# The first part of a four-stage attention kernel reordered: masks and tokens on another queue, the cross products of decoder layer 1 behind its first tokens, extra turns of the identity

**Profiler page.** How to read it: one execution, slowest core, us unless ns; L and a number is a source line. 1 busy time by engine, 2 the same in 40 slices (tenths; PEclk the granted TensorE clock), 3 DMA queues, 4 the chain that set the end, 5 groups by cost and what they waited for, 6 DMA issues and landing times.

```text
span 1095.5 us, 21093 instructions
## 1 busy us (share of the span) xinstructions
PE 1031.6 (94%) x5452; PEld 653.8 (60%) x5452; DVE 726.6 (66%) x4492; ACT 778.8 (71%) x3465; POOL 391.6 (36%) x404
## 2 busy tenths in 40 slices
PE   5799999999999999999999999999999999999974
PEld 4656555666555666655666655656655566655543
DVE  3565788556778565677756588656678855677844
ACT  4485888566898567698666598666688756689831
POOL 4132543133443233343324354223344323344421
PEclk8899999999999999999999999999999999999997
DMA  8401100002300002300002200001300000000000
GB/s 236 130 5 52 34 1 1 1 1 78 85 1 2 1 1 78 86 1 1 1 1 78 66 21 1 1 1 39 103 22 1 1 1 1 21 0 1 2 0 23
DMA packets 31804, 32.42 MB, mean 30 GB/s; under 512 B 3982, under 2 KB 27710, under 8 KB 30910
## 3 DMA queue, kind: packets, MB, share of 16 engines
q1 hardware_dynamic: 31678, 31.00, 10.3%
HBM read 30.47 MB, written 0.52 MB: 28 GB/s over the span
## 4 chain that ended last, share of the span: by engine, by line
PE 82%; DVE 10%; issue 3%; ACT 2%; DMA 1%; SPq 1%; DVEq 1%; POOL 0%; ACTq 0%
PE sum L1034 24%; PE S L1002 22%; PE T L1014 11%; PE W L892 4%; PE W L800 4%; PE W L861 4%; PE W L783 3%; PE W L838 2%; DVE Pb L1415 2%; PE W L817 2%; PE W L856 2%; DVE XN L1269 1%; DVE stats L1258 1%; DVE X L1337 1%; DVE PT L1432 1%
## 5 line engine op out<-in xcount | busy, mean ns | idle before, releaser
L1207 ACT ACTIVATE Pb<-Pb,mn 128x128 f32<-128x128 f32 (+1 forms) x1536 | 560.7, 370 | 76.1 <-DVE mn L1415 75.9
L666 POOL TENSOR_TENSOR Pb<-Pb,rsum 128x512 f32<-128x512 f32 (+2 forms) x336 | 324.1, 968 | 608.8 <-DVE rsum L1423 608.3
L1207 ACT ACTIVATION_READ_ACCUMULATOR Pb<-Pb,mn 128x1 f32 x1536 | 292.6, 191 | 0.0
L1415 DVE CUSTOM_DVE_ANT_0 Pb<-S,late_bias 128x128 f32<-128x128 f32 x768 | 175.3, 285 | 129.9 <-PE S L1002 129.6
L1014 PEld LDWEIGHTS T<-ident,Pb 128*128 128x128 f32 (+2 forms) x1296 | 164.7, 146 | 154.7 <-issue 124.0
L1002 PE MATMUL S<-GV,XT 128*128 128x512 f32 x384 | 197.9, 603 | 1.4 <-DVE mn L1415 0.8
L1014 PE MATMUL T<-ident,Pb 128*128 128x128 f32 (+2 forms) x1296 | 196.6, 273 | 0.2 <-POOL Pb L666 0.2
L1034 PE MATMUL sum<-PT,GV 128*128 128x512 f32 x384 | 192.9, 594 | 0.0
L1432 DVE COPY PT<-T 128x512 f32<-128x512 f32 (+1 forms) x240 | 157.2, 655 | 47.6 <-PE T L1014 46.2
L1415 DVE CUSTOM_DVE_ANT_0 Pb<-S,cross_bias 128x77 f32<-128x77 f32 x768 | 132.4, 232 | 67.8 <-PE S L1002 64.1
L1034 PE MATMUL sum<-PT,Vc 128*128 128x512 f32 (+2 forms) x264 | 135.5, 602 | 0.0
(11 more groups left out here) (167 smaller groups left out, 1008.0 us busy)
## 6 DMA issues: line engine op xcount, KB each, us to landing
sakv<-in_L_xattn_sa_kv SPq DMA_DIRECT2D x6, 1024.0 KB, 5.4
caq<-in_L_xattn_ca_q SPq DMA_DIRECT2D x6, 512.0 KB, 8.4
cakv<-in_L_xattn_ca_kv SPq DMA_DIRECT2D x12, 256.0 KB, 7.4
saq<-in_L_xattn_sa_q SPq DMA_DIRECT2D x6, 512.0 KB, 6.8
saow<-in_L_xattn_sa_ow SPq DMA_DIRECT2D x6, 512.0 KB, 3.8
w<-in_L_xattn_ff_w SPq DMA_DIRECT2D x12, 256.0 KB, 3.1
caow<-in_L_xattn_ca_ow SPq DMA_DIRECT2D x30, 96.0 KB, 3.9
GV<-in_mask_BxSxS_ik SPq DMA_DIRECT2D x1, 1536.0 KB, 8.5
```

What stands on the lines that cost most here:

```text
L666: nc.gpsimd.tensor_tensor(rows, rows, r, ALU.mult).then_inc(sem(f"{unit.name}_weights"), 1)
L1207: last = nc.scalar.activation(Pb[:, s, t * w:(t + 1) * w], Pb[:, s, t * w:(t + 1) * w], ACT.Exp, bias=mn[:, s, t:t + 1], scale=-1.0, accum ...
L1415: last = nc.vector.tensor_tensor_reduce(out=Pb[:, s, cols], in0=S_ps[n % 2][:, cols], in1=row_bias, scale=1.0, scalar=3.4e38, op0=ALU.add, ...
```

**Starting point.**

| | before |
|---|---|
| median of 3 executions | 1100.13 us (1099.97 to 1101.94) |
| the profiled execution | 1097.28 us, its span 1095.5 us |
| TensorE busy (matmuls) | 1031.6 us, 94% |
| ScalarE, VectorE, GpSimd busy | 778.8 us (71%), 726.6 us (66%), 391.6 us (36%) |
| the chain that ended last | TensorE 82%, VectorE 10%, issue 3% |

**Reference program.**

```python
# x: (2, 512, 128), ctx: (2, 77, 64); mask: (2, 512, 512), mask2: (2, 1, 77)
def latent(x, ctx, W):                      # stages L0 and L3
    q, k, v = x @ Wq + bq, ctx @ Wk + bk, ctx @ Wv + bv
    w = softmax(q @ k.T / sqrt(128), axis=1)         # over the 512 tokens
    return layer_norm(w @ v + x, eps=1e-6) * gamma + beta
def attend(x, ctx, W):                      # stage L1
    Q, K, V = x @ Wq + bq, ctx @ Wk + bk, ctx @ Wv + bv
    return x + softmax(Q @ K.T * 128 ** -0.5) @ V @ Wo + bo
def decoder(src, t, mask, mask2):           # stage L2: 6 layers, 16 heads of 64
    for p in layers:
        tn = ln(t, norm_g, norm_b); t = mha(tn, tn, sa, mask) + t
        tn = ln(t, norm_g, norm_b); t = mha(src, tn, ca, mask2) + t
        tn = ln(t, pre_g, pre_b);   t = t + relu(tn @ w1 + b1) @ w2 + b2
    return t
# mha: scores where the mask is 0 become -1e9, then a softmax over the keys
```

**Modification.** The loads of `x` and of the two mask parts are issued by ScalarE, the others stay with SyncE in a new order. ScalarE's squares of the mask (for the flag) are cut into four and stand behind the first batch's tokens of stage L1, no longer ahead of the key copy of L1. The two batches of L1 are interleaved anew, and the first layer norm of the decoder (`first`) is written out by hand behind each batch's L1 residual. `ck`, `cv` and `cG` of layer 1 leave `PRE` and become jobs of the decoder at ticks 1 to 9, where the first batch is turned at tick 1. `keep(n)` lets TensorE turn the identity n times (30 turns in all) ahead of waits. ScalarE begins with a one-column exponential.

```diff
+WEIGHTS0_AT = (0, 1, 3, 5, 6, 8)
...
-            self.normalise(b, ("xn", 0, b, 0), (0, 0, 1))
             self.early[1 + 4 * b].append(("xn", 0, b, 0))
+        first = [[(kind, 0, i) for kind in ("ck", "cv")] for i in range(3)] + [[("cG", 0, i, r) for r in range(2)] for i in range(3)]
+        for events, dt in zip(first, WEIGHTS0_AT, strict=True):
+            self.jobs[1 + dt] += events
...
-PRE_KV = [[(kind, 0, i) for kind in ("ck", "cv")] for i in range(3)]
...
-PRE_CG = [[("cG", 0, i, r) for r in range(2)] for i in range(3)]
-PRE_END = [("small", 0), *PRE_CG[0], *PRE_CG[1], *PRE_CG[2]]
-PRE = Ring("pre", PRE_CQ + PRE_KV[0] + PRE_KV[1] + PRE_TQ + PRE_KV[2] + PRE_END, 3)
+PRE = Ring("pre", PRE_CQ + PRE_TQ + [("small", 0)], 3)
+SQUARES = 4
...
-            load("L0", "Wk", "Wq")
-            load_x(0)
-            load("L0", "bk")
-            load_x(1)
-            load("L0", "bq", "Wv")
+            load("L0", "Wk", "bk", "Wq", "bq", "Wv")
             load_rows("L0", bv["L0"], "bv")
-            load_mask(slice(KEYS, T), "late_mask_in")
-            load("L1", "Wk", "Wq", "bk", "bq")
-            load_mask(slice(0, KEYS), "mask_in")
-            load("L1", "Wv")
+            load("L1", "Wk", "bk", "Wq", "bq", "Wv")
             load_col("L0", gam_col, "gamma")
             load_col("L0", bet_col, "beta")
             load_col("L1", bv_col, "bv")
-            load_cross_q(0)
-            load_cross_kv(0)
             sp.dma_start(wo1[:], a["L1_xattn_Wo"]).then_inc(sem("L1_Wo_in"), 16)
-            load_rows("L0", gam["L0"], "gamma")
             load_rows("L0", bet["L0"], "beta")
             load_rows("L1", bo1, "bo")
+            load_rows("L0", gam["L0"], "gamma")
+            load_cross_q(0)
             load_q(0)
+            load_small_rows()
+            load_kv(0)
+            load_cross_kv(0)
+            sp.dma_start(norm_g[:], col(a["L2_xattn_norm_g"])).then_inc(sem("norm_in"), 16)
+            sp.dma_start(norm_b[:], col(a["L2_xattn_norm_b"])).then_inc(sem("norm_in"), 16)
+            load_o(0)
             sp.dma_start(cross_bias[:].bitcast(I32), a["mask_Bx1xS2_if1"].rearrange("b a m -> a b m").broadcast_to([P, B, M]))\
               .then_inc(sem("cross_mask_in"), 16)
-            sp.dma_start(norm_g[:], col(a["L2_xattn_norm_g"])).then_inc(sem("norm_in"), 16)
-            sp.dma_start(norm_b[:], col(a["L2_xattn_norm_b"])).then_inc(sem("norm_in"), 16)
-            load_kv(0)
-            load_small_rows()
+            sp.dma_start(b2[:], a["L2_xattn_ff_b2"][0:L].rearrange("(a l) p -> a l p", a=1).broadcast_to([P, L, E]))\
+              .then_inc(sem("b2_in"), 16)
...
+            for b in range(B):
+                root("first", slice(b * TB, (b + 1) * TB), b + 1)
...
                 for e in to_fill:
+                    if ring is FAST.ring and ring.count(e) == 1:
+                        pe.wait_ge(sem(f"pre_free{ring.bank(e)}"), PRE.total[ring.bank(e)])
...
+            def keep(n):
+
+                for i in range(n):
+                    nc.tensor.transpose(W_ps[2][:, i % TB * P:(i % TB + 1) * P], ident[:], ident[:])
+
             pe.wait_ge(sem("consts"), 2)
+            keep(5)
             pe.wait_ge(sem("ctx_in"), 32)
             for b in range(B):
                 last = nc.tensor.transpose(S_ps[0][:, b * M:(b + 1) * M], ctx_in[0:M, b, :, :].rearrange("p d c -> p (d c)"),
                                            ident[0:M, 0:M])
             last.then_inc(sem("ctx_turned"), 1)
+            keep(3)
+            pe.wait_ge(sem("ctx_sb"), 1)
+            key_operands("L0", S_ps[1]).then_inc(sem("L0_k"), 1)
             pe.wait_ge(sem("L0_Wq_in"), 16)
             nc.tensor.transpose(sum_ps[:, 0:P], wq["L0"][:], ident[:]).then_inc(sem("L0_wqT"), 1)
-            pe.wait_ge(sem("ctx_sb"), 1)
-            key_operands("L0", S_ps[1]).then_inc(sem("L0_k"), 1)
...
+                if b == 0:
+                    key_biases("L0", S_ps[1][:, 0:B]).then_inc(sem("L0_c"), 1)
             value_operand("L0", sum_ps).then_inc(sem("L0_v"), 1)
+            keep(6)
...
+            keep(3)
             pe.wait_ge(sem("L1_k_sb"), 1)
             pe.wait_ge(sem("L1_wqT_sb"), 1)
...
-            pre(*PRE_CQ)
-            for b in range(B):
-                if b == 1:
-                    pe.wait_ge(sem("L1_v_sb"), 1)
-                    pe.wait_ge(sem("L1_Wo_in"), 16)
-                    for i in range(B):
-                        last = nc.tensor.matmul(S_ps[0][0:M, i * P:(i + 1) * P], vT1[:, i, :], wo1[:], start=True, stop=True)
-                    last.then_inc(sem("L1_vo"), 1)
-                    pre(*PRE_KV[0])
+            keep(8)
+
+            def second_tokens(b):
                 pe.wait_ge(sem("L0_norm"), b + 1)
                 turned(XN, b, T_ps[b]).then_inc(sem("B_turned"), 1)
+
+            def second_scores(b):
                 pe.wait_ge(sem("L1_G_sb"), 1)
                 pe.wait_ge(sem("B_xt"), b + 1)
                 for t in range(TB):
                     last = nc.tensor.matmul(T_ps[b][:, t * P:t * P + M], XT[:, (b * TB + t) * P:(b * TB + t + 1) * P],
                                             Go["L1"][:, b, :], start=True, stop=True)
                 last.then_inc(sem("L1_scores"), 1)
-            pe.wait_ge(sem("bad_rows"), 1)
-            pe.wait_ge(sem("unmasked"), 2)
-            pe.wait_ge(sem("L1_c_sb"), 1)
-            nc.tensor.matmul(S_ps[1][0:1, 0:3], ones[:], bad_parts[:], start=True, stop=True).then_inc(sem("bad_sum"), 1)
-            pre(*PRE_KV[1])
-            pe.wait_ge(sem("L1_vo_sb"), 1)
-            for b in range(B):
+
+            def second_turn(b):
                 pe.wait_ge(sem("L1_exp"), b + 1)
                 for t in range(TB):
                     last = nc.tensor.transpose(T_ps[b][0:M, t * P:(t + 1) * P], P1[:, b, t * M:(t + 1) * M], ident[:])
                 last.then_inc(sem("L1_turned"), 1)
-                if b == 0:
-                    pre(*PRE_TQ)
+
+            def second_values(b):
                 pe.wait_ge(sem("L1_wT"), b + 1)
                 for t in range(TB):
                     last = nc.tensor.matmul(T_ps[b][:, t * P:(t + 1) * P], OP[0:M, b, t * P:(t + 1) * P],
                                             vo["L1"][0:M, b, :], start=True, stop=True)
                 last.then_inc(sem("L1_out"), 1)
-            pre(*PRE_KV[2])
+
+            second_tokens(0)
+            keep(5)
+            second_scores(0)
+            pe.wait_ge(sem("L1_v_sb"), 1)
+            pe.wait_ge(sem("L1_Wo_in"), 16)
+            for i in range(B):
+                last = nc.tensor.matmul(S_ps[0][0:M, i * P:(i + 1) * P], vT1[:, i, :], wo1[:], start=True, stop=True)
+            last.then_inc(sem("L1_vo"), 1)
+            pre(*PRE_CQ)
+            second_turn(0)
+            second_tokens(1)
+            pe.wait_ge(sem("L1_vo_sb"), 1)
+            second_values(0)
+            second_scores(1)
+            pre(*PRE_TQ)
+            pe.wait_ge(sem("bad_rows"), 1)
+            pe.wait_ge(sem("unmasked"), SQUARES)
+            pe.wait_ge(sem("L1_c_sb"), 1)
+            nc.tensor.matmul(S_ps[1][0:1, 0:1 + SQUARES], ones[:], bad_parts[:], start=True, stop=True).then_inc(sem("bad_sum"), 1)
+            second_turn(1)
+            second_values(1)
+            pre(("small", 0))
             pe.wait_ge(sem("pads_zero"), 1)
-            pre(*PRE_END)
...
-                for k in range(PRE.banks):
-                    pe.wait_ge(sem(f"pre_free{k}"), PRE.total[k])
+                if unit is not FAST:
+                    for k in range(PRE.banks):
+                        pe.wait_ge(sem(f"pre_free{k}"), PRE.total[k])
...
+            def load_mask(columns, name):
+                act.dma_start(full_bias[:, :, columns].bitcast(I32),
+                             a["mask_BxSxS_ik0"][:, :, columns].rearrange("b (t p) k -> p (b t) k", p=P)).then_inc(sem(name), 16)
+
+            act.wait_ge(sem("consts"), 2)
+            nc.scalar.activation(omin[:, 0:1], ones[:], ACT.Exp)
+            for b in range(B):
+                act.dma_start(X[:, b * TB:(b + 1) * TB, :], a["x"][b].rearrange("(t p) e -> p t e", p=P))\
+                   .then_inc(sem(f"x_in{b}"), 16)
             act.wait_ge(sem("ctx_turned"), 1)
             nc.scalar.activation(ctxT[:], S_ps[0][:, 0:BM], ACT.Copy).then_inc(sem("ctx_sb"), 1)
+            load_mask(slice(KEYS, T), "late_mask_in")
+            load_mask(slice(0, KEYS), "mask_in")
+            act.wait_ge(sem("L0_k"), 1)
+            key_copy("L0", S_ps[1]).then_inc(sem("L0_k_sb"), 1)
             act.wait_ge(sem("L0_wqT"), 1)
             nc.scalar.activation(wqTo["L0"][:], sum_ps[:, 0:P], ACT.Copy).then_inc(sem("L0_wqT_sb"), 1)
-            act.wait_ge(sem("L0_k"), 1)
-            key_copy("L0", S_ps[1]).then_inc(sem("L0_k_sb"), 1)
...
-            act.wait_ge(sem("mask_in"), 16)
-            for i in range(2):
-                nc.scalar.activation(GV[:, 12 * i:12 * i + 4, 0:KEYS], full_bias[:, 4 * i:4 * i + 4, 0:KEYS].bitcast(I32),
```

(164 more changed lines are left out.)

1 line of the change is left out of this document (removed).

**Effect.** The edit hardly moved the run time (-0.31%).

| | before | after |
|---|---|---|
| median of 12 executions each | 1100.75 us (1098.50 to 1101.94) | 1097.03 us (1096.22 to 1098.51) |
| the profiled execution, its span | 1097.28 us, 1095.5 us | 1096.86 us, 1095.0 us |
| TensorE busy | 1031.6 us | 1036.7 us |

The ratio is 0.9969, with a 95% interval of 0.9960 to 0.9978. On the two chips of the experiments 8 of 30 and 7 of 29 executions of before took 1105 to 1108 us, at a granted clock of 0.973 to 0.975 against 0.980 to 0.983 in the others, which widens the intervals of the ratios there, while none of the 77 executions of changed kernels took over 1101.06 us.

A forecast was written before the change was run, and what follows sets the result against it. TensorE was taken to set the time, almost without a gap from 68.08 us on, so only the way there counted: -4.6 - 5.5 - 2.8 + 4 = -8.9 us, 1100.1 becoming 1091 us, range 1086 to 1097.

The forecast's parts named there:

- 4.6 us for the mask squares ahead of L1: TensorE's 4.62 us wait for L1's copies, behind mask load and ScalarE's squares: 4.6 us counted as removed.
- 5.5 us for the cross products ahead of the first tokens: First batch's normalised rows, ready at 41.29 us, are turned at 46.80 since cross products go first: 5.5 us gained.
- 2.8 us for the clock: 40 to 50 us, clock 0.58, TensorE busy 6.60 us: no wait and extra identity turns keep it up, 2.8 us gained.
- 4 us for making the cross products later: Cross products made between the first self-attention operands; TensorE has gaps but 9.27 of 10 us busy: 4 us cost.
- The way to the first tokens: Ahead of the first decoder tokens: 4.6 us off for the mask wait and 5.5 us for the cross products.
- The case made for a time of 1104 us: Strongest opposite case: later first part, nine more jobs and copies delay first softmax by 8.9 us; slower given 0.05.
- a later start by some 5 us: In the 1104 us case, masks on a second queue hold up small weights; first part starts some 5 us later.
- The turns themselves: Extra identity turns on TensorE mostly fill waits: cost put at 0.

**Why the prediction was wrong.**

The main cause of the measured gain is the clock ahead of the first decoder tokens: with only the 30 extra turns of the identity taken out, the changed kernel took 1099.38 us against 1097.10 us beside it, 2.3 us of a gain of some 3 to 3.7 us, and was no longer clear of the kernel before (ratio 0.9982, 0.9961 to 1.0004). Less work made the kernel slower, and the mean granted clock was 0.980 to 0.982 in all twelve executions without the turns, 0.986 to 0.988 in the twelve with them. The new order, from which most of the gain was forecast, earns little or nothing by itself: what it takes off the way to the first tokens comes back behind them. What the turns would bring to the kernel before, in its old order, was not run.

The forecast was 1091 us: 4.6 us for the mask squares ahead of L1, 5.5 us for the cross products ahead of the first tokens and 2.8 us for the clock, less 4 us for making the cross products later. Point by point:

- The way to the first tokens: forecast 10.1 us shorter, the clock not counted, measured 9.74 us (46.80 to 37.06 us). That the two are so near is luck, since the parts are not. With the cross products alone put back ahead of them, the first tokens stood at 46.66 us: making the products later moved them by 9.6 us, where 5.5 us was forecast, and the rest of the change by 0.1 us against one trace of before and 3.6 us against the other (50.25 us), where 4.6 us was forecast for the squares and 2.8 us for the clock. That the squares account for any of it is not shown: with them put back ahead of L1 the first tokens stood at 35.74 us, as in the trace of the change beside it, and the median was 1.3 us higher with overlapping ranges. The masks were there by 15.04 us in that run, where the squares began at 17.25 us before. The squares held L1's key copy back by 1.7 us (18.36 against 16.67 us), but one of them no longer stood ahead of the first batch's exponentials, and these began just 0.1 us later (24.77 against 24.65 us).
- The price of making the cross products later is the step that failed. Forecast 4 us, measured 9.1: from the first tokens to the first product with the values the kernel before took 24.74 us, with TensorE busy for 22.18 of them; the changed one took 33.82 us, busy for 28.12. The 4 us were worked out from one of the three jobs of `cG`. The three jobs of `ck` and `cv`, 2.9 us of TensorE before, moved with them and were put at nothing:

```profile
27.71 1.06 PE L762 MATMUL W<-ctxT,cakv 64*128 64x154 f32 x12
...
31.45 1.06 PE L762 MATMUL W<-ctxT,cakv 64*128 64x154 f32 x12
...
37.58 0.80 PE L762 MATMUL W<-ctxT,cakv 64*128 64x154 f32 x8
```

  The 5.94 us of moved work found no room there, and 3.14 us of new idle time, which the forecast did not have either, came on top: VectorE and ScalarE make the copies of the cross products in a fixed order, behind the second batch's layer norm and between the exponentials, and the jobs share three PSUM banks. With the cross products alone put back the time was 1095.89 us, so making them later is worth nothing, or costs a microsecond; with the same jobs moved on behind the first chunks it was 1095.22 us. I had read 9.27 busy of 10 us off the stretch from 50 to 60 us, which says that there is little room, and still let the work cost less than itself. The case made for a time of 1104 us counted nine added jobs; they are six. Its other half, a later start by some 5 us, did not come: the first product of L0 stands at 5.10 us, where it stood at 4.65.
- The clock: forecast 2.8 us from the low stretch between 40 and 50 us. There the change loses just 0.6 us (7.13 us busy at a clock of 0.92), but it has a low stretch from 27.9 to 41.6 us in its first trace and from 35.5 to 42.4 us in its second. As an estimate, busy time times the clock's shortfall, summed over half microseconds, gives what TensorE lost up to the first product with the values: 5.5 us in one execution of before, 8.8 us in another, 6.2 and 3.4 us in two of the change and 10.7 us in the change without its turns. What the turns bring lies elsewhere than forecast, ahead of 27 us: in the six traces of kernels with them the clock first fell at 27.1 to 42.6 us, in the three of kernels without them at 14.3 to 17.6 us. The Trainium skill, "TensorE: Matmul & The Clock Gate", section "What's actually happening", says that the default state is throttled and activity releases the throttle, with two clock levels. The traces agree where they bear on it: the clock is either 1.00 or 0.50 in each of them, 2.4 or 1.2 GHz, and filling the waits ahead of 20 us kept it at 1.00 there.
- The turns themselves: forecast to cost nothing, and that held as far as the runs show, since the kernel with them is the faster one. More of them are no help: with 28 more the clock stayed at 1.00 until 42.6 us, but the first tokens came at 35.92 us (37.06 and 35.74 us in two traces of the change), TensorE then waited 2.67 us for VectorE's copy of the first cross values, the clock fell there, and the time was 1098.86 us.
- The base: I worked from a trace of 1097.28 us, an execution faster than all the timed ones. In a second trace of the kernel before (1100.73 us) the masks landed 2.0 us later and the first tokens came at 50.25 us. From there the change takes 13.2 us off the way and the ramp, the stretch from the first tokens to the first product with the values, gives 9.0 back, 4.2 in all. In that first execution the same sum is 9.74 - 9.08 = 0.7 us.

So the failure is one term, the return of moved work, mis-sized by 5 us: half the jobs and all the new waits were left out of it. With 9.1 us in its place the forecast's sum would be a gain of 8.9 - 5.1 = 3.8 us, close to what was measured, but by luck: the first tokens gained more from the moved products than forecast, and less from the rest.

**What to carry to other kernels.**

Before work is moved into a later stretch, list all of it, and read the idle time of the engine at the destination: here it was 2.56 of 24.74 us, and 5.94 us of moved work cost 9.1 us. Take that idle time as the most that can be room. In an order fixed at build time, also look at where the other engines' copies of the moved work will stand, since an engine that arrives earlier waits for them (0.83 us became 2.67 with more turns of the identity). And compare the profiled execution with the timed ones before sums of a few microseconds are built on it.

**What the hardware showed unasked.**

The same program ran with its low clock at different places and for different times. It first fell at 17.6 or at 14.3 us in two executions of before, at 27.9 or 35.5 us in two of the change; of the first 80 us TensorE stood at 0.50 for 17.1 or 27.3 us in before and for 13.7 or 6.8 us in the change. The Trainium skill, "TensorE: Matmul & The Clock Gate", section "What's actually happening", calls the number of slow matmuls at a kernel's start run-variable in the same kernel; these four traces show the like behind the start. What that is worth is not shown by itself: the spans of before differ by 3.3 us, but there the masks also landed 2.0 us later.

A short fall amid dense work can be priced. In the two traces of the change the same matmuls, turns of the decoder's tokens, stand at 500.84 us in the first and at 499.61 us in the second, 1.2 us earlier, behind the same waits of 1.11 and 0.62 us. In the second alone the clock is then 0.50, from 499.7 to 503.2 us, and the next query weights are turned at 503.56 us in the first and at 504.01 us in the second: 1.7 us lost, and with it the lead. So its span is the longer one (1095.6 against 1095.0 us), though its first product with the values came 1.2 us earlier.

The granted clock reads 1.00 in the first 10 us, but TensorE is not at that rate at the start. Two matmuls of 64 rows by 154 columns, twice in the first trace of before, at the start and at a granted clock of 1.00 later:

```profile
4.65 0.88 PE L702 MATMUL S<-ctxT,L0wk 64*128 64x154 f32 x2
...
15.46 0.53 PE L702 MATMUL S<-ctxT,L1wk 64*128 64x154 f32 x2
```

In the second trace of before this line took 0.88 us at 16.36 us too, inside the stretch with a clock of 0.50. So a clock of 1.00 ahead of the first change of level is to be held against the duration of a known matmul.
